# Order of the low half and the product on VectorE, and separate buffers for the last tile, in a fused long-convolution and feed-forward kernel

### What is the reference?

```python
# L0: X is (4, 2048, 256)
xp = (einsum('btd,de->bte', X, Wp) + bp).reshape(B, T, 4, D)
f  = (pos @ Wf + bf).reshape(T, 3, D)          # filters from a sine position code
y  = xp[:, :, 0, :]
for i in range(3):                              # causal long convolution, then a gate
    conv = irfft(rfft(y) * rfft(f[:, i]))       # zero padded to 2T
    y = conv * xp[:, :, i + 1, :]
x = layernorm(x + y)
# feed-forward with int8-valued weights, scale 1/127, hidden 768
h = silu(x @ wg.T) * (x @ wu.T)
x = layernorm(x + h @ wd.T)
```

### What does the change do?

In steps with even k VectorE makes `low(u + 1, k / 2)` before `multiply(u, k)`, where it did so after it. The last tile of the feed-forward stage writes its sum to `zl`, a view of `x1[:, 0]`, in place of `zz`, and its statistics to slot 0 of `bst`, `mv`, `rs` and `nb`, in place of slot 1; the waits for the tile before, on VectorE and GpSimd, are gone.

```diff
+        zl = x1[:, 0]
...
                 for h in range(2):
                     act.wait_ge(rstd, 2 * NA + h)
-                    normalise(oo[:, 1], zz, 1, 2 * h, oo_ready)
+                    normalise(oo[:, 1], zl, 0, 2 * h, oo_ready)
                     if h == 0:
-                        normalise(oo[:, 1], zz, 1, 1, oo_ready)
+                        normalise(oo[:, 1], zl, 0, 1, oo_ready)
...
-                        out=zz[:, 2 * h:2 * h + 2, :], in0=...
+                        out=(zz if k < NA - 1 else zl)[:, 2 * h:2 * h + 2, :], in0=...
...
+                        if k % 2 == 0 and u + 1 < NU:
+                            low(u + 1, k // 2)
                         if u < NU and k < NE:
                             multiply(u, k)
-                        if k % 2 == 0 and u + 1 < NU:
-                            low(u + 1, k // 2)
...
                 stats2(k - 1, count2(k))
-                dve.wait_ge(oo_ready, k * NB + 1)
                 for h in range(2):
                     sum2_half(k, h)
                     dve.wait_ge(zz_ready, k * 2 + h + 2)
                     for b in (2 * h, 2 * h + 1):
-                        last = nc.vector.bn_stats(bst[:, 1, b, :], zz[:, b, :])
+                        last = nc.vector.bn_stats(bst[:, 0, b, :], zl[:, b, :])
                     last.then_inc(stats, 1)
                     dve.wait_ge(stats, 2 * NA + h)
-                    if h == 0:
-                        dve.wait_ge(rstd, 2 * NA - 1)
                     nc.vector.memset(tick[:, 0:1], 0.0)
                     for b in (2 * h, 2 * h + 1):
-                        last = nc.vector.bn_aggr(mv[:, 1, b, :], bst[:, 1, b, :])
+                        last = nc.vector.bn_aggr(mv[:, 0, b, :], bst[:, 0, b, :])
                     last.then_inc(mean_ready, 1)
                 dve.wait_ge(rstd, 2 * NA + 1)
...
-                nc.vector.tensor_scalar(oo[:, 1, NB - 1, :], zz[:, NB - 1, :], rs[:, 1, NB - 1:NB], nb[:, 1, NB - 1:NB],
+                nc.vector.tensor_scalar(oo[:, 1, NB - 1, :], zl[:, NB - 1, :], rs[:, 0, NB - 1:NB], nb[:, 0, NB - 1:NB],
...
                 root(1, count2(NA - 1))
-                pool.wait_ge(oo_ready, (NA - 1) * NB + 1)
-                root(1, 2 * NA, slice(0, 2))
-                root(1, 2 * NA + 1, slice(2, 4))
+                root(0, 2 * NA, slice(0, 2))
+                root(0, 2 * NA + 1, slice(2, 4))
```

More of the change, by code:

```diff
@@ L860, in sum2_half @@
                     nc.vector.scalar_tensor_tensor(
-                        out=zz[:, 2 * h:2 * h + 2, :], in0=b_d[h][:, :].rearrange("p (b c) -> p b c", b=2),
+                        out=(zz if k < NA - 1 else zl)[:, 2 * h:2 * h + 2, :], in0=b_d[h][:, :].rearrange("p (b c) -> p b c", b=2),
                         scalar=QS / HS, in1=x1n[:, k % 3, 2 * h:2 * h + 2, :], op0=ALU.mult,
```

### What does the profiler show before the change?

How to read it: one execution, slowest core, us unless ns; L and a number is a source line. 1 busy time by engine, 2 the same in 40 slices (tenths; PEclk the granted TensorE clock), 3 DMA queues, 4 the chain that set the end, 5 groups by cost and what they waited for, 6 DMA issues and landing times.

```text
span 837.5 us, 16270 instructions
## 1 busy us (share of the span) xinstructions
PE 756.7 (90%) x6068; PEld 556.2 (66%) x6068; DVE 549.3 (66%) x1092; ACT 497.3 (59%) x976; POOL 419.1 (50%) x483
## 2 busy tenths in 40 slices
PE   6999989998888888888888888888999999999994
PEld 5888878886666666666666666664556656655663
DVE  5787767777666666766666666765656665666544
ACT  4355544443676666767766555435777577667743
POOL 3455535442333333333423333569787777787543
PEclk9999999999999999999999999999999999999997
DMA  8669759998877678777877979501113111310101
GB/s 292 207 202 311 241 202 303 317 322 300 241 217 212 182 221 228 200 200 206 226 211 203 276 205 292 165 27 51 51 51 96 57 51 54 98 51 26 51 28 50
DMA packets 161997, 144.97 MB, mean 173 GB/s; under 512 B 4096, under 2 KB 145408, under 8 KB 161664
## 3 DMA queue, kind: packets, MB, share of 16 engines
q1 hardware_dynamic: 160064, 138.50, 54.5%
q10 hardware_dynamic: 1856, 5.44, 2.0%
HBM read 109.58 MB, written 34.34 MB: 172 GB/s over the span
## 4 chain that ended last, share of the span: by engine, by line
PE 81%; issue 8%; DVE 7%; POOL 2%; ACT 1%; DMA 0%; POOLq 0%; DVEq 0%; ACTq 0%
PE bank L373 21%; PE bank L445 18%; PE bank L427 14%; PE bank L466 9%; PE bank L386 7%; PE bank L407 4%; DVE yl L823 4%; PE bank L409 3%; PE bank L408 3%; DVE prod L790 2%; PE bank L437 1%; POOL x L232 1%; PE bank L504 1%; DVE bst L829 0%; DMA xt<-in_XT 0%
## 5 line engine op out<-in xcount | busy, mean ns | idle before, releaser
L980 POOL TENSOR_TENSOR y<-y,gate 128x512 f32<-128x512 f32 (+1 forms) x108 | 124.1, 1154 | 232.9 <-DVE y L814 221.3
L373 PE MATMUL bank<-wps,xs 128*128 128x512 f32 x768 | 182.0, 396 | 9.0 <-DVE wps L748 6.8
L790 DVE TENSOR_TENSOR prod<-bank,wfx 128x512 f32<-128x512 f32 x180 | 124.4, 691 | 100.1 <-PE bank L386 99.2
L427 PE MATMUL bank<-prod,ei 128*128 128x256 f32 x720 | 186.1, 381 | 0.0
L373 PEld LDWEIGHTS bank<-wps,xs 128*128 128x128 f32 x768 | 144.1, 189 | 41.0 <-POOL xs L1007 10.3
L445 PE MATMUL bank<-xh,wq 128*128 128x512 f16 x384 | 145.6, 379 | 2.0 <-DVE hf L855 1.6
L445 PE MATMUL bank<-xl,wq 128*128 128x512 f16 x384 | 145.5, 379 | 0.0
L1007 POOL TENSOR_TENSOR xs<-xt,xs 128x256 fp32r<-128x256 f32 x128 | 92.8, 741 | 104.6 <-ACT xs L577 104.5
L999 POOL TENSOR_TENSOR hl<-hf,hh 128x512 f16<-128x512 f32 x95 | 109.2, 1158 | 54.1 <-ACT hh L634 53.9
L407 PE MATMUL bank<-yh,toep 128*128 128x64 f16 x768 | 88.3, 193 | 49.0 <-issue 26.7
L427 PEld LDWEIGHTS bank<-prod,ei 128*128 128x128 f32 x720 | 122.8, 190 | 11.5
(11 more groups left out here) (76 smaller groups left out, 1259.5 us busy)
## 6 DMA issues: line engine op xcount, KB each, us to landing
toep<-filter_rows SPq DMA_DIRECT2D x43, 1024.0 KB, 6.8
gate<-gates SPq DMA_DIRECT2D x48, 512.0 KB, 3.6
xt<-in_XT SPq DMA_DIRECT2D x31, 512.0 KB, 5.4
gates<-st SPq DMA_DIRECT2D x24, 512.0 KB, 4.1
gates<-toep SPq DMA_DIRECT2D x24, 512.0 KB, 4.2
xr<-in_X SPq DMA_DIRECT2D x16, 512.0 KB, 4.9
out_x<-oo SPq DMA_DIRECT2D x15, 512.0 KB, 3.2
toep<-filter_rows SPq DMA_DIRECT2D x10, 512.0 KB, 7.2
```

The lines of the kernel that those rows point to most:

```text
L373: mm = pe.matmul(b_proj[n % PBK][:, :], xs[:, n % XSS, hx, k, :], wps[:, hw, k, p * 512:(p + 1) * 512], start=(k == 0 and q == 0), stop=(k ...
L427: mm = pe.matmul(b_out[m % 2][:, half * W:(half + 1) * W], ei[:, h, e0 * P:(e0 + 1) * P], prod[:, n % 3, h, :], start=(h == 0), stop=(h == 1))
L790: nc.vector.tensor_tensor(prod[:, n % 3].rearrange("p r (c b) -> p r c b", b=NB), b_state[:, 0:W].rearrange("p (c b) -> p c b", b=NB).unsq ...
L980: nc.gpsimd.tensor_tensor(y[:, u % NG, a:a + count, :], y[:, u % NG, a:a + count, :], gate[:, a:a + count, :], ALU.mult).then_inc(gated, 1)
```

### How fast was the old version?

| what | us |
|---|---|
| median of 3 runs | 840.88 (840.73 to 841.27) |
| profiled execution | 839.26 |
| its span | 837.5 |
| TensorE busy (matmul) | 756.7 (90%) |
| VectorE busy | 549.3 (66%) |
| ScalarE busy | 497.3 (59%) |
| GpSimd busy | 419.1 (50%) |
| mean granted clock | 0.995 |

### What was predicted before the run?

The prediction took TensorE's waits for yl ahead of toeplitz to bound the convolution stage. From 840.9 us it took 45 (49 less 4 at unit boundaries) and 2.9 at the end, giving 793; 2 for late loads made 795, range 789 to 807.

### What happened to the run time?

The changed kernel takes 779.61 us (median; 778.79 to 784.59) against 841.08 us. The profiled span fell from 837.5 to 777.0 us.

The account below looks back on a forecast made before the run.

Parts of the forecast that it names:

- Where the low half would go: Convolution stage, VectorE: yl runs from 402.4 to 403.1, inside 0.86 us of VectorE idling, and the product starts when it did.
- the forecast's way to a slower kernel: Convolution stage: late yh delays yl, product and state, 0.6 us more in each of 88 pairs; about 846 us, chance 0.015.
- The worth of a wait: TensorE ahead of odd-step toeplitz (L407): 0.52 us idle in the pair shown, 49.0 us summed; pair from 3.80 to 3.28.
- Unit boundaries: Convolution stage, two steps without slack per boundary: 0.3 to 0.4 us of waiting left at each, 4 us in all.
- Transfers: Filter and gate loads: share of their engines rises from 0.76 to 0.88, some now and then late, 2 us added.
- The tail: Kernel's end: zz waits for TensorE, not the tile before's ACT outputs, starting near 826.5 instead of 829.45; 2.9 us less.

### Why the direction was right and the size was not

**Main cause of the measured outcome.** In each of 88 pairs of steps of the convolution stage TensorE waited, ahead of the odd step's matmuls inside a tile (toeplitz, L407), for the low fp16 half of y (`yl`), which VectorE made behind the even step's product (`prod`). Each of these waits cost TensorE 0.68 to 0.69 us, about 60 us in all. With the order of these two alone exchanged the kernel took 783.1 us against 840.4: 57.3 us. The idle time before the toeplitz matmuls fell from 49.0 to 3.9 us. Over a pair, from product to product, 3.8 us became 3.1.

**Where the low half would go: right.** The forecast put the low half into the 0.86 us in which VectorE idled between the odd and the even product. In the trace after it starts at 370.31, right behind the odd product, ends at 371.00, and the even product starts at 371.18, released by TensorE. So the forecast's way to a slower kernel (ScalarE's high half late, and so the low half and the product behind it) did not arise.

**The worth of a wait: the step that failed.** The forecast added up the idle time that the rows show, 49.0 us over the stage; in its pair of steps that was 0.52 us for a wait, and 3.28 us for the pair without it. It so measured the wait from the end of the row of the readout, the matmul group ahead (404.08), to the next matmul (404.60). But without a wait the next matmul doesn't begin at that end: it begins 0.87 us after the readout's start, 0.16 us before its row ends. The distance from the readout's start to the start of the toeplitz matmul shows this in five kernels, in one pair and as the mean of the 87 odd steps in which a readout stands right before toeplitz (in the 88th, the stage's first, none does):

| kernel | one pair, us | mean of 87, us | idle shown in that pair, us | run time, us |
|---|---|---|---|---|
| before | 1.55 | 1.569 | 0.52 | 840.4 |
| low half in two instructions, toeplitz after the first | 1.28 | 1.306 | 0.25 | 817.2 |
| after, with a wait for the product added | 0.95 | 1.071 | none | 795.1 |
| before, with the order alone exchanged | 0.87 | 0.911 | none | 783.1 |
| after | 0.87 | 0.893 | none | 779.6 |

The price of the wait in that pair was 1.55 - 0.87 = 0.68 us, and 88 x 0.68 = 60 us in place of the 49 that the idle time adds up to. The whole stage of the trace before says the same: its even steps, where nothing waits, have a mean distance of 0.877 us (77 steps), so the 87 waits cost 87 x (1.569 - 0.877) = 60.2 us, of which the rows show 47.0 as idle. The 13.2 us that they don't show, 0.15 us a wait, are most of the 15.5 us by which the gain exceeded the forecast.

The means also account for the run times. Times 87 they make 57.2 us between the kernel before and the one with the order alone exchanged (measured 57.3), 22.9 between before and the split low half (23.2), 34.4 from there to the order exchanged (34.1, for 21.3 us of shown idle time), and 15.5 for the added wait (15.5). All four agree within 0.3 us, which leaves next to nothing for any other place in the kernel. Shortening the waits with the split low half gave 23.2 us of run time for 23.8 us of shown idle time; the 0.15 us came only where the wait vanished.

With 0.68 in place of 0.52 the forecast's own sum, with its deductions for unit boundaries and transfers, would have been 841 - 60 + 4 - 2.9 + 2 = 784 us, 4 to 5 us from the measured 779.6; the range was drawn around the mis-sized sum and began at 789.

Two rows before could have told it. The even step of the same trace, which had no wait, had its toeplitz matmul at 402.37, while the readout's row ran from 401.50 to 402.53.

```profile
401.50 1.03 PE L427 MATMUL bank<-prod,ei 128*128 128x256 f32 x4
...
402.37 0.19 PE L407 MATMUL bank<-yh,toep 128*128 128x64 f16 x1
```

The Trainium skill, "Perfetto Trace Analysis", section "Tensor Engine Instruction (MATMUL, LD_WEIGHTS)", says that the profiler's end of a matmul is estimated from its size; the Trainium skill, "TensorE: Matmul & The Clock Gate", section "Step-by-step: what each phase is for", says that one matmul's drain overlaps the fill of the next. This trace agrees, with a successor's start 0.16 us ahead of the row's end. Whether the 0.16 us is this drain or a modelled end that lies too late, no run here shows; they show its size, and the price does not depend on it.

**A rival that fell.** ScalarE's waits for the low half fell from 57.5 us in the kernel before to 9.5 us in the one after, and its earlier start might have carried the surplus. With a wait for the product put in front of toeplitz, ScalarE waited as little (9.3 us), and the kernel still lost 15.5 us, of which the shown idle time explains 7.6. VectorE's longer work on the split low half (0.15 us a pair more) might have lengthened that kernel; but its 23.2 us are what TensorE's distances give, and the 13.2 us hidden in the waits stand in the trace of the kernel before, which has no split.

**Unit boundaries: a term that was not there. Transfers: about right.** The forecast took 4 us off the gain for the steps at the boundaries of units and 2 us for late loads. The waits cost 60.2 us by the trace before, and exchanging the order alone gave 57.3; of the 2.9 us between them, 2.6 are idle time put down to filter loads, so nothing is left for the boundaries. TensorE's idle time ahead of the state matmuls, where a late product would show, is 9.1 us in the kernels before and after alike. This term, too large by 4 us, is most of what the sum with the right price still missed. Transfers went to 0.94 of their engines in the stretch from 300 to 350 us and to 1.03 from 400 to 450, above the 0.88 forecast from 0.76, because the pace rose more; toeplitz matmuls waited for them 1.2 us in the whole of the kernel after.

**The tail: right.** The forecast was 2.9 us. The stretch from the last matmul to the end fell from 10.9 to 7.9 us; with the tail's part of the change alone the kernel took 837.9 us against 840.4, a gain of 1.3 to 3.3 us.

### What carries over to other kernels?

The price of a wait on TensorE is read from start to start, against the same pair of instructions where nothing waits, and not from the end of a row to the next start: here the gap showed 0.52 us and the wait cost 0.68. Making the wait shorter gave what the gap showed here, and removing it wholly gave 0.15 us more each time, which for 88 waits was a fifth of the gain; and the added wait cost time (0.08 to 0.09 us a pair) where the rows show no gap at all. An operation whose inputs are ready early belongs ahead of the one that waits for TensorE, as long as it ends before that wait does; here, in the pair shown, it had 0.18 us to spare.

### What did the runs show of the hardware?

The subtraction to fp16 took 681 ns for 512 elements per partition and 415 ns (mean) for 256, so that the split in two saved TensorE 0.27 us of waiting (1.55 - 1.28) and not the 0.32 expected. The filter and gate loads ran at 1.03 of their 16 engines' time for 50 us, as the profile counts it, with a load's median time to landing at 8.0 us in place of 6.8, and still cost 1.2 us of TensorE's waiting in all. The kernel has three filter buffers, so that a load is issued well ahead of its use, which may be why; no run here had fewer.
